# A fused attention, delta-rule and MLP layer: extra mask matmuls into an unused bank in eight waits of TensorE per block

**Profile.** The page is one execution under the profiler, slowest core; times in us unless marked ns, Lnnn a source line. Parts: engine busy times, 40 slices in busy tenths (PEclk is TensorE's granted clock), DMA queues, the critical chain, the costliest instruction groups (busy, mean ns, idle before and its releaser), DMA issues.

```text
span 1441.5 us, 22091 instructions
## 1 busy us (share of the span) xinstructions
PE 1096.0 (76%) x8600; PEld 737.7 (51%) x8600; DVE 939.1 (65%) x2409; ACT 511.4 (35%) x1043; POOL 170.3 (12%) x251
## 2 busy tenths in 40 slices
PE   4477778676968897788779896879779887970587
PEld 2244545353546654666447653656446645750365
DVE  3612368796887577766777577765776678668801
ACT  2033254225423543226423542336322633360121
POOL 2000000300030001200040002100040004011300
PEclk9578979888989998899979998899889998995789
DMA  9202012102210022011200131002200100020000
GB/s 294 83 22 69 20 51 74 51 23 67 66 38 23 23 81 61 13 30 67 74 29 23 31 91 49 7 30 74 73 23 22 59 26 1 15 66 0 15 8 8
DMA packets 82824, 67.70 MB, mean 47 GB/s; under 512 B 47200, under 2 KB 74016, under 8 KB 81184
## 3 DMA queue, kind: packets, MB, share of 16 engines
q1 hardware_dynamic: 76320, 60.74, 13.8%
q10 hardware_dynamic: 6400, 5.54, 1.4%
HBM read 45.55 MB, written 20.32 MB: 46 GB/s over the span
## 4 chain that ended last, share of the span: by engine, by line
PE 47%; DVE 17%; DMA 13%; ACT 9%; SPq 7%; ACTq 3%; issue 3%; POOL 0%; DVEq 0%
DMA k_stack<-k_pieces 8%; PE bank L1423 7%; PE bank L1673 6%; PE bank L1415 6%; PE bank L1600 4%; SPq L391 4%; PE bank L1692 4%; PE bank L1528 3%; PE bank L1479 3%; DVE lane_buf L1157 3%; PE bank L1625 2%; DVE mx L978 2%; DVE state L1169 2%; PE bank L1395 2%; DVE state L1176 2%
## 5 line engine op out<-in xcount | busy, mean ns | idle before, releaser
L689 ACT ACTIVATE probs<-bank 128x512 f32<-128x512 f32 x256 | 151.1, 597 | 264.1 <-PE bank L1513 258.4
L1528 PE MATMUL bank<-probs,v_ext 128*9 128x128 f32 x2048 | 169.9, 289 | 23.4 <-ACT probs L689 22.8
L978 DVE TENSOR_REDUCE mx<-bank 128x2 f32<-128x320 f32 x256 | 120.7, 485 | 99.4 <-PE bank L1479 95.5
L1673 PE MATMUL bank<-feat_c,wgu 128*128 128x256 f32 (+1 forms) x384 | 104.4, 430 | 56.1 <-DVE hid_c L1224 49.2
L1474 PE MATMUL bank<-edge_mask,identb 128*128 128x64 bf16 x512 | 64.2, 211 | 101.9 <-DVE mx L978 52.8
L1508 PE MATMUL bank<-tri_mask,identb 128*128 128x512 bf16 x256 | 106.7, 417 | 21.5 <-DMA q_stack<-m_rows 21.5
L1528 PEld LDWEIGHTS bank<-probs,v_ext 128*9 128x9 f32 x2048 | 85.9, 93 | 70.8 <-issue 24.4
L338 POOL TENSOR_TENSOR lane_buf<-state,q_l 128x128 f32<-128x128 f32 x128 | 83.6, 682 | 323.9 <-DVEq L1182 323.9
L1673 PEld LDWEIGHTS bank<-feat_c,wgu 128*128 128x128 f32 (+1 forms) x384 | 78.6, 209 | 78.8 <-DVE hid_c L1224 51.1
L1157 DVE TENSOR_TENSOR lane_buf<-state,til 128x128 f32<-128x128 f32 x256 | 102.3, 399 | 17.8 <-POOL lane_buf L574 10.2
L1474 PEld LDWEIGHTS bank<-edge_mask,identb 128*128 128x128 bf16 x512 | 34.0, 103 | 155.7 <-DVE mx L978 67.2
(11 more groups left out here) (161 smaller groups left out, 1796.8 us busy)
## 6 DMA issues: line engine op xcount, KB each, us to landing
k_stack<-k_pieces SPq DMA_DIRECT2D x64, 128.0 KB
k_pieces<-conv SPq DMA_DIRECT2D x48, 128.0 KB, 2.6
q_stack<-q_pieces SPq DMA_DIRECT2D x96, 64.0 KB
k_stack<-k_pieces SPq DMA_DIRECT2D x64, 64.0 KB
k_l<-lane_k SPq DMA_DIRECT2D x8, 512.0 KB, 3.7
q_l<-lane_q SPq DMA_DIRECT2D x8, 512.0 KB, 5.2
q_pieces<-conv SPq DMA_DIRECT2D x24, 128.0 KB, 2.3
tok<-in_x SPq DMA_DIRECT2D x8, 256.0 KB, 2.7
```

The costliest lines, as they stand in the source:

```text
L689: act.activation(probs[:, u % 2], score_bank[u % 2][:], ACT.Exp, scale=float(DK) ** -0.5).then_inc(exp_done, 1)
L978: dve.tensor_reduce(mx[:, g, 2 * v:2 * v + 2], bank[1 + u % 2][:, 0:2 * SPAN].rearrange("p (h k) -> p h k", h=2), AX.X, ALU.max).then_inc( ...
L1528: last = pe.matmul(bank[5][row:row + VE, col:col + W], v_ext[:, b, kb, h, :], probs[:, u % 2, (hp * 2 + kb) * W:(hp * 2 + kb + 1) * W], st ...
L1673: last = pe.matmul(late_bank[i % 2][0:m, g * BT:(g + 1) * BT], wgu[:, k, g * INTER + 128 * i:g * INTER + 128 * i + m], fc[:, k], start=(k ...
```

**Starting point.**

| | before |
|---|---|
| median of 3 runs | 1450.53 us (1445.96 to 2063.39) |
| the profiled execution | 1443.33 us, span 1441.5 us |
| mean granted TensorE clock | 0.878 |
| TensorE matmul busy | 1096.0 us (76%), 8600 instructions |
| VectorE busy | 939.1 us (65%) |
| ScalarE busy | 511.4 us (35%) |
| GpSimd busy | 170.3 us (12%) |
| chain that ended last, by engine | PE 47%, DVE 17%, DMA 13%, ACT 9%, SP queue 7% |
| DMA queues | 67.70 MB, mean 47 GB/s |

**Reference program.**

```python
x = x + sliding_window_attention(layernorm(x), Wq, Wk, Wv, Wo)   # 32 heads of 8, window 128
x = x + ffn(layernorm(x))           # 4-bit weights dequantised, rank-16 LoRA, relu, 256 -> 1024 -> 256
x = x + attn_b(layernorm(x))        # below
x = x + ffn(layernorm(x))           # same weights again

# attn_b: conv + delta-rule scan + gated MLP
h = rms(x); q, k, v = (silu(silu(causal_dwconv(h @ W.T, conv))) for each)   # q, k l2-normalised per head
beta = sigmoid(h @ Wbeta.T)
for t in tokens:                     # per batch and head, state S is 8 x 8
    err = S @ k[t] - v[t];  S = S - beta[t] * outer(err, k[t]);  o[t] = S @ q[t]
x = x + rms(o) @ Wout.T
h2 = rms(x);  x = x + (silu(h2 @ Wgate.T) * (h2 @ Wup.T)) @ Wdown.T          # inner width 704
```

**Change tried.** A helper writes products of identity and triangle mask (128x128 by 512 columns, bf16) into a bank that nobody reads at that point. It is called in eight places: 12 before the row maxima of group 3, where the wait for them (m_in) is also moved behind the wait for the exponent; 2, 6 and 12 before three score passes of the next block; 14 before the late stage's first transposes; 6 before a later score pass; 8 before the output sums; 9 before the late FFN. Nothing else is changed.

```diff
+BUSY = {"rows": 12, "late": 14, "sums": 8, "feat": 9, "third": 6}
+BUSY_MAX = {0: 2, 1: 6, 2: 12}
...
+            def keep_busy(count, spare):
+
+                for _ in range(count):
+                    pe.matmul(spare[:], identb[:], tri_mask[:].rearrange("p (o t) -> p o t", o=1)
+                              .broadcast_to([128, 2, 2 * W]), start=True, stop=True, skip_group_check=True)
+
...
-                if v == 0:
-                    pe.wait_ge(m_in[r], turns(n, g) * 48)
                 if u >= 2 or n:
                     pe.wait_ge(exp_done, n * N_UNITS + u - 1)
                 pb = score_bank[u % 2]
+                if g == DONE_EARLY and v == 0:
+                    keep_busy(BUSY["rows"], pb)
+                if v == 0:
+                    pe.wait_ge(m_in[r], turns(n, g) * 48)
...
                     for v in range(UPG, UPG + 4):
+                        if after_p and v - UPG in BUSY_MAX:
+                            keep_busy(BUSY_MAX[v - UPG], bank[3])
                         scores_max(n + 1, v)
...
                 if tail:
+                    keep_busy(BUSY["late"], bank[3])
                     pe.wait_ge(m_copied, min(n * NG + NG + 2 if front else n * NG + NG, NB * NG))
                     turn_c(s, 1)
...
                     for v in range(2 * UPG, DONE_EARLY * UPG):
+                        if v == 2 * UPG + 2 and tail:
+                            keep_busy(BUSY["third"], bank[0])
                         scores_max(n + 1, v)
...
                     if scan:
+                        keep_busy(BUSY["sums"], bank[0])
                         output_sums(t, front)
...
                     turn_c(s, 2)
+                    if following:
+                        keep_busy(BUSY["feat"], bank[0])
                     ffn_c_up(s, 0, HALF, following)
```

**Effect.** Run time went down by 2.8%.

The changed kernel takes 1409.24 us (median of 4 runs, 1407.66 to 1410.55), against 1452.08 us before (median of 4 runs) in the same comparison. One of the four runs before took 2063.39 us and, as a slow run, is left out of the ratio. The ratio is 0.9718, 95% interval 0.9684 to 0.9753: about 41 us less.

The account below looks back on a forecast made before the run. The prediction took the chain of waits from engine to engine, TensorE its largest part, as the bound. Six blocks of 5.5 us give 33 us, less about 5 in the last blocks: net 28 below some 1448, so 1420 us, range 1402 to 1444.

Parts of the forecast that it names:

- Free fillers: Three long waits of TensorE: 12, 12 and 14 fillers at 0.21 us fit inside 3.27, 3.00 and 3.64 us, delaying nothing.
- the feared overrun at the low clock: Long waits: fillers at 0.4 us overrun by 1.5 and 2 us, ending near 1482 us; slower by over 2%: 0.05.
- Size per block: Six blocks: clock kept behind the long waits gives 5.5 us each, 33 us in all.
- the three terms of the long waits: Clock kept per block: 1.0 us behind row maxima, 2.0 behind score passes, 2.5 behind the late wait.
- The small term for the row maxima: Behind the row maxima: 1.0 us, as the stack transfer lands at 559.05 regardless and its unfilled wait grows to nearly 3 us.
- the fillers in the shorter waits: Behind the third, sums and features waits: the clock is mostly kept already, so fillers gain 0.
- the last blocks: Last two or three blocks: 14 late fillers meet shorter waits, cost 3 us each less returned clock, about 5 us in all.

**Why the prediction was nearly right in time and wrong in two of its steps.**

**The main cause is the clock, and it is shown.** The changed kernel took 1409.2 us against 1452.1 us because TensorE spent about 141 us less at 1.2 GHz: the profiled executions have mean granted clocks of 0.878 over 1441.5 us and 0.925 over 1405.9 us, which is 352 and 211 us at the lower level. With every filler taken out and only the reordered wait left, the kernel took 0.03% more than before (interval -0.15% to +0.22%), at clock 0.875. Over eight kernels (the one before and seven with different sets of fillers) the span follows the time at the lower clock, from 361 us at span 1444.6 to 211 us at 1405.9. The Trainium skill, page "TensorE: Matmul & The Clock Gate", section "What's actually happening", says that the default state is throttled and that activity releases it. The traces agree: around the late stage's wait of one steady block the mean clock was 0.80 before and 1.00 with 14 fillers in the wait.

**Free fillers: right in the steady blocks.** The prediction priced a filler at 0.21 us from two starts in the trace and said that 12, 12 and 14 of them fit into waits of 3.27, 3.00 and 3.64 us. They left 0.54, 0.31 and 0.51 us of idleness in the steady block from 504 us on, so they cost nothing there, and the feared overrun at the low clock did not come. (Its price of 4 us in each of eight blocks makes 1480 us on the base of 1448, not the 1482 that the prediction gives.) In the last block with an attention the 14 late fillers did not fit: the next transposes came 3.0 us later, measured against the kernel before, as the prediction had priced it.

**Size per block: right in the sum, partly by luck.** It gave 33 us for six blocks at 5.5 us. The traces give 3.3, 3.9, 6.5, 6.8, 6.2 and 6.1 us, 32.8 in all: the two early blocks fell 3.8 us short and the four steady ones were 3.6 us over. In the steady blocks (the four that repeat every 160.3 us in the kernel before, from 510 us on) the three terms of the long waits were about right on average: row maxima 0.8 us (forecast 1.0), score passes 2.2 (forecast 2.0), late stage 2.2 (forecast 2.5). The small term for the row maxima rested on the fear that the unfilled wait for the stack behind them would grow and lose the clock. In one of the four blocks that wait was 2.21 us, the clock stayed and the place gave 2.4 us; in the three others the place gave 0.1 to 0.3 us. In the first of these three the wait was 2.87 us and the stretch around it had a mean clock of 0.87 (in the second line, a window from 700.20 to 712.00 us, the clock is the third number from the end):

```profile
707.21 0.23 PE L1482 MATMUL bank<-edge_mask,identb 128*128 128x64 bf16 x2 [2.87 <-DMA k_stack<-k_pieces]
```

```profile
700.20:712.00 11.80, 8.60 (x75) 4.49 (x74) 5.92 (x18) 2.38 (x5) 0.00 (x0) 0.87 0.16 60
```

**The step that failed: the fillers in the shorter waits, which "keep a clock that is mostly kept already: 0".** With fillers in the three long waits alone the kernel reached a ratio of only 0.985, about 21 us, where the prediction's terms gave these waits the whole 28. The fillers in the three short waits for VectorE's maxima (0.8 to 1.6 us before) are worth about 19 us more once the others stand. The prediction counted one of the three, the wait of 1.61 us with 6 fillers, among those at 0 and the two others with the score passes; how the 19 us divide among them was not measured by runs. The fillers before the sums and the features are worth some 10 us beside all the others.

For the wait of 1.61 us the premise was wrong already in the kernel before. In all four steady blocks the 14 us around it had a mean clock of 0.88, which is over 3 us at half speed per block. Windows of two of these blocks, from the kernel before:

```profile
623.00:637.00 14.00, 11.65 (x110) 7.74 (x107) 6.75 (x20) 2.92 (x10) 0.00 (x0) 0.88 0.13 33
783.30:797.30 14.00, 11.64 (x108) 7.57 (x106) 6.52 (x19) 2.92 (x10) 0.00 (x0) 0.88 0.13 37
```

The same stretch of the second of these blocks in the changed kernel, and then with the fillers of the three short waits left out:

```profile
765.00:779.00 14.00, 13.05 (x122) 8.24 (x120) 6.99 (x20) 2.92 (x10) 0.00 (x0) 1.00 0.14 39
```

```profile
776.00:790.00 14.00, 11.83 (x104) 7.62 (x104) 6.59 (x19) 2.92 (x10) 0.00 (x0) 0.76 0.12 39
```

The changed kernel has 1.00 there in three of the four blocks and gains 1.5 to 1.7 us between the late stage and the next block in each of these three.

For the sums and the features the premise was true of the kernel before, whose waits of 2.26 and 2.47 us did leave the clock at 1.00. That was a property of that schedule, not of those waits: with only the late stage filled the same two waits (2.27 and 2.06 us) were followed by 16 matmuls in 6.57 us and a mean clock of 0.68, and the whole kernel gained nothing (1447.8 us in one run, beside 1446.2). What is kept at one place can be lost at the next, and the places' shares do not add.

**The second step that failed: the last blocks.** The prediction took off 5 us for late-stage fillers that meet shorter waits. From the start of the last attention block on, the kernel gained 4.3 us instead: in the last attention block 14 fillers pushed the transposes back, but the 24 gate matmuls behind them fell from 7.13 to 5.45 us, and in the drain 14 fillers fit a wait of 3.46 us and 48 gate matmuls went from 13.07 to 10.77 us. Before:

```profile
1218.37 7.13 PE L1673 MATMUL bank<-feat_c,wgu 128*128 128x256 f32 x24 [2.20 <-ACT feat_c L653]
...
1393.92 1.09 PE L1395 MATMUL bank<-ident,tok_c 128*128 128x128 f32 x4 [3.46 <-ACT tok_c L798]
1395.68 13.07 PE L1673 MATMUL bank<-feat_c,wgu 128*128 128x256 f32 x48 [0.67 <-ACT feat_c L653]
```

After:

```profile
1183.49 3.19 PE L1461 MATMUL bank<-tri_mask,identb 128*128 128x512 bf16 x14
1186.51 0.60 PE L1397 MATMUL bank<-ident,tok_c 128*128 128x128 f32 x4
1187.79 5.45 PE L1685 MATMUL bank<-feat_c,wgu 128*128 128x256 f32 x24 [0.68 <-ACT feat_c L655]
...
1363.12 10.77 PE L1685 MATMUL bank<-feat_c,wgu 128*128 128x256 f32 x48 [0.68 <-ACT feat_c L655]
```

So 1420 us was about 11 us too high. In the spans of the two profiled executions the gain was 35.6 us where 28 were forecast: 32.8 us in the six blocks (forecast 33), 4.3 us in the last ones (forecast -5) and -1.5 us ahead of the six, which the forecast left out. The other 3 us lie between the forecast's base of 1448 us and the runs. That the six blocks came out right is the luck told above: the steady blocks gained more, by the term put at 0, and the early ones less.

**What stays open.** What decides whether a given wait of 1.6 to 2.9 us costs the clock. Waits of the same length in the same place came out differently: with the three long waits filled, the wait of 2.26 us before the sums was followed by a stretch at 0.80 in one block, and one of 2.27 us by a stretch at 1.00 in the next. Length alone does not decide it. The Trainium skill, page "TensorE: Matmul & The Clock Gate", section "What's actually happening", says that the activity monitor runs freely and is not restarted by the kernel. By that, the outcome would depend on where a wait falls against it. The runs agree in that shifting other work changed the outcome at untouched waits, but none of them held a schedule fixed and moved only its phase. That the outcome goes by this phase is therefore not shown.

**What to carry to other kernels.**

Where TensorE is on the critical path and runs at half speed after its waits, matmuls into a bank that nobody reads cost nothing as long as they end before the wait does (14 that did not fit delayed TensorE by 3.0 us in one block): count them by the wait in the trace divided by the start-to-start time of one (0.21 us here). Fill all the waits of a repeating block, also those that look harmless in the present profile; filling one alone gained 11 us in one place and nothing in another, in one run each. Look in the profile before for low clock behind short waits too: here it stood behind one of 1.61 us in every steady block. Judge by the mean granted clock and the time of the whole kernel, not by the stretch that was filled.

**What the runs showed of the hardware that was not expected.**

- A microsecond less at the lower clock was worth a quarter of a microsecond of span, not half: 35.6 us of span for 141 us. Part of the slow time is idleness or work that ends in a wait, and there speed is worth little: in one steady block the kernel before was at half speed for the 4 us from the row maxima to the landing of the stack transfer, and the changed kernel gained 0.6 us there. The Trainium skill, page "TensorE: Matmul & The Clock Gate", section "Terms", puts the penalty at the throttled time multiplied by the share of the clock that is withheld. With half of the clock withheld, an estimate by that page for 141 us is 70 us. The measurement gives half of that.
- A low stretch does not have to begin at the wait: with only the row maxima filled, the passes right behind a 2.88 us wait ran at full speed for 1.5 us before the mask matmul went from 0.39 to 0.61 us.
